# Epsilon as a third triple of the aggregation, and matmuls on zeros in front of the first scores of tiles 20 and 22

## The chip, the cores and the metric

The kernel runs on the 8 cores of one Trainium2 chip. Each core works on one of 8 sequences, with no traffic between cores. The metric is the device time of the slowest core in microseconds (us).

## The reference

Each core gets x, 512 tokens of 128 features, and passes it through four blocks. Each block adds its branch to x and normalises the sum over the 128 features.

```python
def _layernorm(x, axis=-1, eps=1e-05):
    m = jnp.mean(x, axis=axis, keepdims=True)
    v = jnp.var(x, axis=axis, keepdims=True)
    return (x - m) / jnp.sqrt(v + eps)

x = _layernorm(x + attention(x, W_DKV, W_UK, W_UV, W_UQ, W_O))   # causal, 16 heads of 8, keys and values of rank 32
x = _layernorm(x + mlp(x, U1, V1, b1, U2, V2, b2))               # gelu, 512 hidden, matrices of rank 32
x = _layernorm(x + recurrence(x, W_A, W_B, W_C))                 # h = h A^T + x B^T; y = h C^T
x = _layernorm(x + gated(x, w_gate, w_up, w_down))               # silu(gate) * up, 384 hidden, integer weights / 127
```

In the recurrence, A, B and C are first divided by their largest singular value, which ten power iterations estimate. The recurrence over a block of 128 tokens is one sequence.

## The kernel before

All work on a core is written out by hand, as one ordered list for each engine; semaphores tie the lists together. An engine executes its list in order, so an instruction that waits holds up all that stand behind it on its engine.

**Attention** is split into 40 tiles of scores, `s1(k)`, each 128 partitions x 512, ten to a group of four heads. TensorE writes the tiles in three PSUM banks in turn. A tile has a kind ("A", "B" or "C", which blocks of queries and keys it holds), a pair of heads `pp` and a head `u` of the pair. The operands of head `u` sit on partitions 64u to 64u + 49, so a score matmul uses 50 rows in one half of the array, the lower for u = 0 and the upper for u = 1. `mask1(k)` adds the causal mask with two matmuls on 64 rows of the same half. VectorE's `reduce(k)` takes the row maxima of the tile. The maxima go back into the operands, and a second pass, `s2(k)`, makes the scores again, transposed and with the maximum subtracted; ScalarE takes the exponential (line 577), GpSimd masks the diagonal blocks (line 487), and `pv(n, j)` multiplies with the values (line 1022, four heads side by side in the columns of the array, 128 rows each). Tile `s1(k)` waits until `k - 2` tiles have been reduced.

Between the tiles TensorE also makes the products for the spectral norms, `spectral(i)`. Numbers 4 and 5 are six matmuls on few columns each (line 900); number 6 sums the squares (line 931); ScalarE copies them, and GpSimd then takes three groups of square roots (line 459) and goes through a chain of 21 dependent scalings (line 470), sigma and the last product, `spectral(7)`, from which the normalised matrices come.

TensorE's list around tiles 18 to 25 is:

```python
spectral(3); s1(18); max_t(1, 0); s1(19); s1(20); mask1(18)
mask1(19); mask1(20); s2(5); s2(6); s2(7); spectral(4); s1(21); s2(8); mask1(21); s1(22)
mask1(22); s2(9); spectral(5); s2(10); s1(23); mask1(23); s1(24); s2(11); mask1(24); max_t(1, 1)
pv(0, 0); s1(25); s1(26); mask1(25); mask1(26); s2(12); s1(27); mask1(27); spectral(6); pv(0, 1)
```

`keep_warm(bank, n)` (line 814) issues n matmuls on zeros, 128 rows x 512 columns in bf16. It is called in the start phase and in `s1(k)`, between the wait for the bank and the scores, for each k in `WARM_TILES`. The zeros are overwritten by the scores.

**The norms.** For stage s and block i, VectorE does `moments` (line 749, the batch-norm statistics of 128 features: count, mean and count times variance of the even and of the odd elements, six values in all), `aggr` (line 752, which aggregates these two triples into mean and variance) and `eps` (line 755, variance plus epsilon). GpSimd's `root` (line 496) raises to the power -1/2, and VectorE's `norm` (line 758) subtracts the mean and multiplies. Each step waits for the semaphore of the one before. Behind the last `norm` only the store of the output is left.

**Preparation.** VectorE sets some constants at 10 us (lines 664 to 666, `v_aug`, `us`, `max_wide`), right in front of the copy of the first keys (line 668), which the first score matmul (line 958) waits for.

Of the kernel before, what the change touches and what calls it, by code (L numbers as in the profile page):

```python
# [9 lines left out]
ALU = mybir.AluOpType  # L10
# [4 lines left out]
P = 128  # L15
SEQ = 512
BLK = SEQ // P
# [12 lines left out]
EPS_LN = 1e-5  # L30
# [43 lines left out]
SELECTED_ROWS = P  # L74

WARM_START, WARM_FOLD, WARM_HIGH, WARM_MID = 5, 1, 2, 1
WARM_TILES = (12, 14, 16, 18)


SECOND_BANK = ((0, 1), (2, 0))  # L80
# [31 lines left out]
def build_program():  # L112
    nc = bass.Bass("TRN2", target_bir_lowering=False)
# [15 lines left out]
    with ExitStack() as ctx:  # L129
        def sb(name, shape, dt=F32):  # L130
            return ctx.enter_context(nc.sbuf_tensor(name, shape, dt))

        def sem(name):
            return ctx.enter_context(nc.semaphore(name))
# [17 lines left out]
        minus_half = sb("minus_half", [P, 1])  # L152
# [53 lines left out]
        xn = sb("xn", [P, 4, BLK, P])  # L206
        x_t = sb("x_t", [P, 3, BLK, P])
        x_b = sb("x_b", [P, BLK, P])
        stats = sb("stats", [P, 4, BLK, 6])
        mv = sb("mv", [P, 4, BLK, 2])  # L210
        var_eps = sb("var_eps", [P, 4, BLK])
        rstd = sb("rstd", [P, 4, BLK])
        hid = sb("hid", [P, BLK, FC, P])
        low_rank = sb("low_rank", [P, BLK, P])
# [19 lines left out]
        s_vset = sem("vector_constants_set")  # L234
# [54 lines left out]
        s_y = [sem(f"branch_{k}_done") for k in range(4)]  # L289
        s_stats = [sem(f"norm_{k}_stats_ready") for k in range(4)]  # L290
        s_aggr = [sem(f"norm_{k}_moments_ready") for k in range(4)]
        s_eps = [sem(f"norm_{k}_variances_ready") for k in range(4)]
        s_root = [sem(f"norm_{k}_inverse_deviations_ready") for k in range(4)]
        s_norm = [sem(f"norm_{k}_done") for k in range(4)]
        s_tp = [sem(f"norm_{k}_transposed") for k in range(3)]
# [63 lines left out]
        BRANCH = ((B[1], B[2], B[3], B[4]),) + 3 * ((B[3], B[4], B[3], B[4]),)  # L359
# [5 lines left out]
        def state(level, q, back=0):  # L365

            first = PAD + q * P - back
            return h_sb[:, level, first:first + P]
# [42 lines left out]
        def _(pool):  # L411
# [31 lines left out]
            def hi(n, pp):  # L443
                pool.wait_ge(s_max, NT * n + S1_TILES_OF_PAIR[pp])
                nc.gpsimd.tensor_copy(split_max(n, pp, 0), maxima(n, pp))._wait_ge(s_comb, 2 * n + pp + 1).then_inc(s_mhi[2 * n + pp], 1)

            def lo(n, pp):
                nc.gpsimd.tensor_tensor(split_max(n, pp, 1), maxima(n, pp), split_max(n, pp, 0),
                                        ALU.subtract)._wait_ge(s_mhi[2 * n + pp], 1).then_inc(s_mlo[2 * n + pp], 1)
# [11 lines left out]
            def gains():  # L461
                pool.wait_ge(s_se, 2)
                nc.gpsimd.tensor_tensor(root_gain[:, :], gain[:, :], halves[:, 0:1], ALU.pow)._wait_ge(s_const, 8).then_inc(s_gain, 1)
                nc.gpsimd.tensor_scalar(eps_scaled[:, :], root_gain[:, :], EPS_NORM, None, ALU.mult)._wait_ge(s_gain, 1).then_inc(s_gain, 1)
# [25 lines left out]
            def dequant(c):  # L490

                nc.gpsimd.tensor_scalar(wf[:, c, :], wi[:, c, :], DEQUANT, None, ALU.mult)._wait_ge(s_wi, 16).then_inc(s_wf, 1)

            def root(stage, i):

                nc.gpsimd.tensor_tensor(rstd[:, stage, i:i + 1], var_eps[:, stage, i:i + 1], minus_half[:, :],  # L496
                                        ALU.pow)._wait_ge(s_eps[stage], i + 1).then_inc(s_root[stage], 1)
            hi(0, 1); lo(0, 1); gains(); dequant(4); dequant(6); dequant(7); hi(1, 0); lo(1, 0); dequant(3);
            dequant(5); dequant(1); dequant(8); dequant(2); mask(0, 0); hi(1, 1); lo(1, 1); mask(0, 1);
            mask(0, 3); mask(0, 2); odd_products(); even_products(); dequant(0); roots(1); roots(2);  # L500
# [141 lines left out]
        def _(dve):  # L642
            v = nc.vector
# [19 lines left out]
                v.tensor_tensor(parts[:, PARTS * which + 2, :], rest[:, which, :], parts[:, PARTS * which + 1, :], ALU.subtract)._wait_ge(s_mid, which + 1).then_inc(s_low, 1)  # L663
            v.memset(v_aug[:, :, :, HD:HD + 1], 1.0).then_inc(s_vset, 1)
            v.memset(us[:, :, 0:1], 1.0 / P ** 0.5).then_inc(s_vset, 1)
            v.memset(max_wide[:, :, :, :].rearrange("p q i c -> p (q i c)").bitcast(F32), 0.0).then_inc(s_vset, 1)
            dve.wait_ge(s_minus, 3)
            v.tensor_scalar(qk[:, 0, 1, :], bank_s2[:, 2, :], minus_rows[:, :], None, ALU.add)._wait_ge(s_place, 2).then_inc(s_k0[0], 1)  # L668
# [67 lines left out]
            def last_ctx_recip(half):  # L736

                c = LAST_CTX[half][:, 0:2 * P].rearrange("p (k h c) -> p k h c", k=2, h=HPQ)
                v.reciprocal(rsum[:, (QUADS - 1) % 2, 2 * half:2 * half + 2, :], c[:, :, :, HD])._wait_ge(s_lct, half + 1).then_inc(s_rs, 1)
# [6 lines left out]
                                ALU.mult)._wait_ge(s_rs, n + half + 1).then_inc(s_cn, 1)  # L746

            def moments(stage, i):
                v.bn_stats(stats[:, stage, i, :], BRANCH[stage][i][:, 0:P])._wait_ge(s_y[stage], i + 1).then_inc(s_stats[stage], 1)  # L749

            def aggr(stage, i):
                v.bn_aggr(mv[:, stage, i, :], stats[:, stage, i, :])._wait_ge(s_stats[stage], i + 1).then_inc(s_aggr[stage], 1)

            def eps(stage, i):
                v.tensor_scalar(var_eps[:, stage, i:i + 1], mv[:, stage, i, 1:2], EPS_LN, None, ALU.add)._wait_ge(s_aggr[stage], i + 1).then_inc(s_eps[stage], 1)  # L755

            def norm(stage, i):
                v.tensor_scalar(xn[:, stage, i, :], BRANCH[stage][i][:, 0:P], mv[:, stage, i, 0:1], rstd[:, stage, i:i + 1],  # L758
                                ALU.subtract, ALU.mult)._wait_ge(s_root[stage], i + 1).then_inc(s_norm[stage], 1)

            def copy_t(stage, i):
                v.tensor_copy(x_t[:, stage, i, :], TRANSPOSED[i % 2][:, 0:P])._wait_ge(s_tp[stage], i + 1).then_inc(s_tc[stage], 1)

            def copy_b(i):

                if i == 0:
                    dve.wait_ge(s_late, 16 * LATE)
                v.tensor_scalar(x_b[:, i, :], TRANSPOSED[i % 2][:, 0:P], b2[:, :], None, ALU.add)._wait_ge(s_tp[0], i + 1).then_inc(s_xb, 1)

            def copy_power(k):  # L770
                v.tensor_copy(pw[:, k, :, :], POWER[:, 0:2 * P].rearrange("p (i c) -> p i c", i=2))._wait_ge(s_pwd, k + 1).then_inc(s_pw, 1)

            def add(k, q):


                v.tensor_tensor(state(k + 1, q), STATE[q][:, 0:P], state(k, q), ALU.add)._wait_ge(s_level[q], k + 1).then_inc(s_state[q], 1)  # L776

            def product(i):
                up = UP[i % 2][:, 0:HID].rearrange("p (c n) -> p c n", c=HC)
                dve.wait_ge(s_sil, i + 1)  # L780
                v.tensor_tensor(hid2[:, i, :, :], up, sil[:, i, :, :], ALU.mult)._wait_ge(s_up, i + 1).then_inc(s_hid2, 1)
# [8 lines left out]
            ctx_recip(1); ctx_norm(1); copy_ctx(2); ctx_recip(2); ctx_norm(2)  # L790
            copy_last_ctx(0); copy_last_ctx(1); last_ctx_recip(0); last_ctx_norm(0)
            last_ctx_recip(1); last_ctx_norm(1); copy_power(1); moments(0, 0); moments(0, 1); aggr(0, 0); aggr(0, 1)
            eps(0, 0); eps(0, 1); copy_power(2); moments(0, 2); norm(0, 0); moments(0, 3); norm(0, 1); copy_t(0, 0)
            aggr(0, 2); aggr(0, 3); eps(0, 2); copy_t(0, 1); copy_power(3); eps(0, 3); norm(0, 2); copy_b(0)
            copy_b(1); norm(0, 3); copy_t(0, 2); copy_b(2); copy_t(0, 3); copy_b(3); moments(1, 0); aggr(1, 0)
            eps(1, 0); norm(1, 0); moments(1, 1); aggr(1, 1); eps(1, 1); moments(1, 2); norm(1, 1); aggr(1, 2)
            eps(1, 2); moments(1, 3); norm(1, 2); aggr(1, 3); eps(1, 3); add(0, 0); norm(1, 3); add(1, 0); add(0, 1)
            add(2, 0); add(1, 1); add(0, 2); add(3, 0); add(2, 1); add(0, 3); add(1, 2); add(4, 0); add(3, 1)
            add(1, 3); add(2, 2); add(5, 0); add(4, 1); add(2, 3); add(3, 2); add(6, 0); add(5, 1); add(3, 3)
            add(4, 2); moments(2, 0); add(6, 1); aggr(2, 0); add(4, 3); add(5, 2); eps(2, 0); add(7, 1); add(5, 3)  # L800
            add(6, 2); norm(2, 0); moments(2, 1); add(6, 3); add(7, 2); aggr(2, 1); eps(2, 1); add(7, 3); add(8, 2)
            norm(2, 1); add(8, 3); moments(2, 2); aggr(2, 2); eps(2, 2); product(0); norm(2, 2); moments(2, 3)
            aggr(2, 3); eps(2, 3); product(1); norm(2, 3); moments(3, 0); aggr(3, 0); eps(3, 0); norm(3, 0)
            moments(3, 1); aggr(3, 1); eps(3, 1); product(2); norm(3, 1); product(3); moments(3, 2); aggr(3, 2)
            eps(3, 2); moments(3, 3); aggr(3, 3); eps(3, 3); norm(3, 2); norm(3, 3)

        @block.tensor
        def _(pe):
            mm, tr = nc.tensor.matmul, nc.tensor.transpose

            def keep_warm(bank, n):

                for _ in range(n):
                    mm(bank, warm[:, :], warm[:, :].unsqueeze(1).to_broadcast([P, BLK, P]), start=True, stop=True)
# [121 lines left out]
            def s1(k):  # L936
# [17 lines left out]
                dst = bank_s1[:, k % 3, :]  # L954
                if k in WARM_TILES:
                    keep_warm(dst, 1)
# [340 lines left out]
```

## Time and profile before

| | us |
|---|---|
| median of 3 runs | 100.14 (99.96 to 100.28) |
| the profiled execution | 100.14 |
| its span on the slowest core, core 4 | 98.6 |
| spans of the eight cores | 97.4 to 98.6 |
| TensorE busy (matmul) | 91.4 (93%) |
| VectorE busy | 69.0 (70%) |
| ScalarE busy | 52.7 (53%) |
| GpSimd busy | 45.0 (46%) |

The span goes from the first to the last instruction of a core; what lies around it (1.5 us) belongs to the time as well. In the rows PE is TensorE, PEld its weight load, DVE VectorE, ACT ScalarE, POOL GpSimd; L12 is line 12 of the kernel. Matmul durations in a timeline are those of single instructions with their pipeline, so neighbours overlap; the distance from one start to the next tells more.

### The profile page before, as it was taken

Reading aid. Unit: us, or ns where it says so; the run is one execution under the profiler, and the core shown is the slowest. Engines: PE = TensorE matmul, PEld = TensorE weight load, DVE = VectorE, ACT = ScalarE, POOL = GpSimd, SP = SyncE. Lnnn points to the kernel's source line nnn. Section 1 sums busy time; section 2 is a strip of 40 time slices with the busy share of each in tenths; the row PEclk is TensorE's granted clock in tenths of the full one; section 3 lists DMA queues with packets and bytes.
Section 4 is the critical chain, followed back from the end, with each engine's and each line's share of the span. In section 5 each row is a group of like instructions: output and inputs, shape, how many; then the busy total and the mean of one; then the engine's idle time right before and its main releaser. Section 6 shows DMA issues by size and latency. Waiting matters only on the chain.

```text
span 98.6 us, 2428 instructions; the slowest of 8 cores (97.4 to 98.6 us)
## 1 busy us (share of the span) xinstructions
PE 91.4 (93%) x807; PEld 60.8 (62%) x807; DVE 69.0 (70%) x215; ACT 52.7 (53%) x124; POOL 45.0 (46%) x106
## 2 busy tenths in 40 slices
PE   4899899999999999999999799999999999999940
PEld 1332445476768245435345258788789999999940
DVE  3878789988739749989422234994547799886861
ACT  3147663583548727968979487137866800413200
POOL 6505991013897719998897700440242002233240
PEclk9999999999999579999999999999999999999997
DMA  0452765043000000000120000000000000000001
GB/s 0 153 137 82 123 90 75 9 121 125 5 0 8 0 2 4 7 2 0 51 38 0 0 0 0 7 0 0 0 0 0 10 0 0 0 0 7 27 27 53
DMA packets 2787, 2.86 MB, mean 29 GB/s; under 512 B 856, under 2 KB 2232, under 8 KB 2776
## 3 DMA queue, kind: packets, MB, share of 16 engines
q1 hardware_dynamic: 2344, 2.06, 9.1%
q0 software_dynamic: 288, 0.40, 2.0%
q10 hardware_dynamic: 144, 0.26, 0.7%
q8 instruction: 7, 0.11, 0.5%
q14 instruction: 4, 0.03, 0.1%
HBM read 1.64 MB, written 0.26 MB: 19 GB/s over the span
## 4 chain that ended last, share of the span: by engine, by line
PE 63%; POOL 18%; DVE 6%; issue 5%; DMA 3%; ACT 2%; POOLq 1%
POOL scales L470 7%; PE bank_s L1196 5%; POOL probs L487 5%; PE bank_s L1157 4%; POOL nrm L459 3%; PE bank_ctx L1022 3%; PE bank_misc L900 3%; DMA w<-w_in 3%; PE bank_s L822 3%; PE bank_s L1206 3%; PE bank_s L958 2%; PE bank_misc L1196 2%; PE bank_s L1113 2%; PE bank_misc L1142 2%; PE bank_s L1096 2%
## 5 line engine op out<-in xcount | busy, mean ns | idle before, releaser
L577 ACT ACTIVATE probs<-bank_s 128x512 f32<-128x512 f32 x40 | 21.7, 597 | 6.7 <-PE bank_s L1000 3.1
L496 POOL TENSOR_TENSOR rstd<-var_eps,minus_half 128x1 f32<-128x1 f32 x16 | 8.8, 551 | 31.0 <-DVE var_eps L755 30.8
L690 DVE TENSOR_REDUCE row_max<-bank_s 128x4 f32<-128x512 f32 x16 | 10.6, 686 | 2.4 <-PE bank_s L980 2.4
L1022 PE MATMUL bank_ctx<-probs,v_aug 128*9 128x512 f32 (+3 forms) x128 | 11.9, 462 | 0.0
L688 DVE TENSOR_REDUCE row_max<-bank_s 128x1 f32<-128x512 f32 x16 | 10.3, 683 | 1.3 <-PE bank_s L980 1.3
L758 DVE TENSOR_SCALAR xn<-bank_s,mv,rstd 128x128 f32<-128x128 f32 x16 | 6.5, 407 | 2.3 <-POOL rstd L496 2.2
L979 PE MATMUL bank_s<-causal_x,ident_x 64*128 64x256 bf16 (+1 forms) x40 | 8.0, 260 | 0.0
L487 POOL TENSOR_SCALAR_AFFINE_SELECT probs<-probs 128x512 f32<-128x512 f32 x12 | 7.5, 632 | 1.0 <-ACT probs L577 1.0
L470 POOL TENSOR_SCALAR scales<-scales,eps_scaled,nrm 3x1 f32<-3x1 f32 x20 | 6.7, 334 | 1.6
L749 DVE BATCH_NORM_STATS2 stats<-bank_s 128x6 f32<-128x128 f32 x16 | 4.7, 296 | 3.5 <-PE bank_s L1106 2.9
L608 ACT ACTIVATE hid<-bank_s,b 128x128 f32<-128x128 f32 x16 | 4.5, 376 | 4.8 <-PE bank_s L1157 4.8
L1196 PE MATMUL bank_s<-h_sb,pw 128*128 128x128 f32 x42 | 6.9, 276 | 0.0
L692 DVE TENSOR_REDUCE row_max<-bank_s 128x2 f32<-128x512 f32 x8 | 5.3, 684 | 2.0 <-PE bank_s L980 2.0
L776 DVE TENSOR_TENSOR h_sb<-bank_s,h_sb 128x128 f32<-128x128 f32 x24 | 6.3, 290 | 0.6 <-PE bank_s L1196 0.5
L980 PE MATMUL bank_s<-causal_x,ident_x 64*128 64x128 bf16 (+1 forms) x40 | 6.7, 210 | 0.0
L429 POOL DMA_DIRECT2D qk<-parts x6 | 4.0, 798 | 4.9 <-ACT parts L515 4.9
L822 PE MATMUL bank_s<-parts,sel 128*128 128x512 bf16 x21 | 5.7, 379 | 0.2 <-DVE parts L663 0.2
L1196 PEld LDWEIGHTS bank_s<-h_sb,pw 128*128 128x128 f32 x42 | 5.7, 191 | 0.0
L958 PE MATMUL bank_s<-qk 50*128 50x512 bf16 x16 | 5.4, 406 | 0.3 <-DVE qk L668 0.3
L459 POOL TENSOR_TENSOR nrm<-nsq,halves 3x7 f32<-3x7 f32 x3 | 4.4, 1489 | 2.4 <-ACT nsq L515 2.4
L997 PE MATMUL bank_s<-qk 50*128 50x512 bf16 x16 | 5.1, 392 | 0.0
L960 PE MATMUL bank_s<-qk 50*128 50x384 bf16 x16 | 4.8, 328 | 0.1
(211 smaller groups left out, 231.7 us busy)
## 6 DMA issues: line engine op xcount, KB each, us to landing
wi<-wi_in SPq DMA_DIRECT2D x1, 576.0 KB, 5.4
wabc<-wabc_in SPq DMA_DIRECT2D x1, 384.0 KB, 3.3
qk<-parts SPq DMA_DIRECT2D x6, 64.0 KB
qk<-parts POOLq DMA_DIRECT2D x6, 64.0 KB, 4.2
xT<-xT_in ACTq DMA_DIRECT2D x1, 256.0 KB, 3.6
out<-xn SPq DMA_DIRECT2D x4, 64.0 KB, 1.5
qk<-max_rows SPq DMA_DIRECT2D x12, 2.0 KB
w<-w_in SPq DMA_DIRECT2D x1, 80.0 KB, 3.1
```

Source lines behind the costliest of these rows:

```text
L459: nc.gpsimd.tensor_tensor(nrm[:, cols], nsq[:, cols], halves[:, cols], ALU.pow)._wait_ge(s_spr, 6).then_inc(s_po, 1)
L470: nc.gpsimd.tensor_scalar(scales[:, k:k + 1], before, eps_scaled[:, :], nrm[:, k:k + 1], ALU.mult, ALU.add)._wait_ge(s_po, k + 3).then_inc ...
L487: nc.gpsimd.affine_select(out=blk, in_=blk, compare_op=ALU.is_ge, fill=0.0, base=0, pattern=[[0, HPQ], [1, P]], channel_multiplier=-1)._wa ...
L496: nc.gpsimd.tensor_tensor(rstd[:, stage, i:i + 1], var_eps[:, stage, i:i + 1], minus_half[:, :], ALU.pow)._wait_ge(s_eps[stage], i + 1).th ...
L577: nc.scalar.activation(prob_tile(n, kind, pp, u), bank_s2[:, k % 3, :], ACT.Exp, scale=SCALE)._wait_ge(s_s2, k + 1).then_inc(s_exp, 1)
L688: best = v.tensor_reduce(row_max[:, n, FIRST_MAX + 3, pp, u:u + 1], scores, AX_X, ALU.max)
L690: best = v.tensor_reduce(row_max[:, n, 0:THIRDS + 1, pp, u], scores.rearrange("p (t c) -> p t c", c=P), AX_X, ALU.max)
L822: return mm(bank, sel[0:SELECTED_ROWS, w, part, p, :], parts[0:SELECTED_ROWS, PARTS * w + part, :], start=(part == 0), stop=(part == PARTS ...
L958: mm(dst, operand(0, n, pp, u, 3 * P, SEQ), operand(1, n, pp, u, 0, SEQ), start=True, stop=False)
L979: mm(blocks, picked(u, 0), causal_x[rows, HALF * u:HALF * u + P].unsqueeze(1).to_broadcast([HALF, nb, P]), start=False, stop=False)
L1022: last = mm(bank_ctx[32 * h:32 * h + HD + 1, j * P:SEQ], v_aug[:, j, HPQ * n + h, :], prob_block(n, j, h), start=(j == 0), stop=(j == KEY_ ...
L1196: mm(STATE[q][:, 0:P], mT, state(at, q, d), start=True, stop=True)._wait_ge(s_state[q], k + 1).then_inc(s_level[q], 1)
```

## The change

It has two parts that share nothing.

Epsilon goes into the aggregation. The statistics get three more values for each block, a third triple: count 0, mean 0, and 128 times epsilon in the place of count times variance. Two memsets write them once, in VectorE's list among the constants. `aggr` reads nine values and so gives the variance plus epsilon; `eps` goes, 16 calls of it, with its tile and semaphores; `root` waits for `aggr` and reads its result. The first `aggr` waits for the memsets (the semaphore of VectorE's constants at 5).

`WARM_TILES` gets 20 and 22: one matmul on zeros each in front of the scores of these tiles.

```diff
-WARM_TILES = (12, 14, 16, 18)
+WARM_TILES = (12, 14, 16, 18, 20, 22)
...
-        stats = sb("stats", [P, 4, BLK, 6])
+        stats = sb("stats", [P, 4, BLK, 9])
         mv = sb("mv", [P, 4, BLK, 2])
-        var_eps = sb("var_eps", [P, 4, BLK])
...
-                nc.gpsimd.tensor_tensor(rstd[:, stage, i:i + 1], var_eps[:, stage, i:i + 1], minus_half[:, :],
-                                        ALU.pow)._wait_ge(s_eps[stage], i + 1).then_inc(s_root[stage], 1)
+                nc.gpsimd.tensor_tensor(rstd[:, stage, i:i + 1], mv[:, stage, i, 1:2], minus_half[:, :],
+                                        ALU.pow)._wait_ge(s_aggr[stage], i + 1).then_inc(s_root[stage], 1)
...
             v.memset(us[:, :, 0:1], 1.0 / P ** 0.5).then_inc(s_vset, 1)
+            v.memset(stats[:, :, :, 6:8], 0.0).then_inc(s_vset, 1)
+            v.memset(stats[:, :, :, 8:9], P * EPS_LN).then_inc(s_vset, 1)
...
-                v.bn_stats(stats[:, stage, i, :], BRANCH[stage][i][:, 0:P])._wait_ge(s_y[stage], i + 1).then_inc(s_stats[stage], 1)
+                v.bn_stats(stats[:, stage, i, 0:6], BRANCH[stage][i][:, 0:P])._wait_ge(s_y[stage], i + 1).then_inc(s_stats[stage], 1)
...
             def aggr(stage, i):
+
+                if (stage, i) == (0, 0):
+                    dve.wait_ge(s_vset, 5)
                 v.bn_aggr(mv[:, stage, i, :], stats[:, stage, i, :])._wait_ge(s_stats[stage], i + 1).then_inc(s_aggr[stage], 1)
-
-            def eps(stage, i):
-                v.tensor_scalar(var_eps[:, stage, i:i + 1], mv[:, stage, i, 1:2], EPS_LN, None, ALU.add)._wait_ge(s_aggr[stage], i + 1).then_inc(s_eps[stage], 1)
```

In VectorE's list every call of `eps` is left out; the order of the rest is the same.

## Rows read from the trace of the kernel before

**Rows 1.** Span and mean granted clock of two cores.

```profile
core 0: 97.8 us, clock 1.000
...
core 4: 98.6 us, clock 0.976
```

**Rows 2.** TensorE in stretches, core 4: stretch, length, busy (count), clock, DMA.

```profile
30.00:33.00 3.00, 3.00 (x36) 0.90 0.04 7
97.00:98.30 1.30, 0.00 (x0) 0.59 0.29 87
```

**Rows 3.** The same for core 2.

```profile
30.00:33.00 3.00, 3.00 (x36) 0.98 0.03 7
97.00:98.30 1.30, 0.00 (x0) 0.78 0.17 51
```

**Rows 4.** Timeline of TensorE, core 4: start, duration, instruction.

```profile
32.83 1.97 PE L1022 MATMUL bank_ctx<-probs,v_aug 128*9 128x512 f32 x8
```

**Rows 5.** Timeline of TensorE, core 2.

```profile
32.67 1.81 PE L1022 MATMUL bank_ctx<-probs,v_aug 128*9 128x512 f32 x8
```

**Rows 6.** Timelines of TensorE and GpSimd, core 0.

```profile
12.18 0.39 PE L958 MATMUL bank_s<-qk 50*128 50x512 bf16 x2 [0.29 <-DVE qk L668]
...
33.40 1.07 PE L1022 MATMUL bank_ctx<-probs,v_aug 128*9 128x512 f32 x8
...
35.96 1.51 POOL L459 TENSOR_TENSOR nrm<-nsq,halves 3x7 f32<-3x7 f32 x1 [0.88 <-ACT nsq L515]
```

**Rows 7.** The chain that ended last, core 4: start, length, what.

```profile
10.60 0.68 DVE qk L668
...
11.41 0.39 PE bank_s L958 x2
...
36.70 2.76 POOL nrm L459 x2
...
94.77 0.17 DVE var_eps L755
...
95.00 0.55 POOL rstd L496
...
95.64 0.59 POOLq L129
```

**Rows 8.** Timeline of TensorE, core 6: tiles 14, 19, 20 and 22.

```profile
22.64 0.21 PE L980 MATMUL bank_s<-causal_x,ident_x 64*128 64x128 bf16 x1
22.79 0.39 PE L814 MATMUL bank_s<-warm 128*128 128x512 bf16 x1
23.11 0.39 PE L964 MATMUL bank_s<-qk 50*128 50x256 bf16 x2
...
29.05 0.33 PE L960 MATMUL bank_s<-qk 50*128 50x384 bf16 x1
29.06 0.39 PE L958 MATMUL bank_s<-qk 50*128 50x512 bf16 x1
29.23 0.22 PE L961 MATMUL bank_s<-qk 50*128 50x128 bf16 x1
29.28 0.28 PE L979 MATMUL bank_s<-causal_x,ident_x 64*128 64x256 bf16 x2
...
31.03 0.19 PE L980 MATMUL bank_s<-causal_x,ident_x 64*128 64x64 bf16 x1
31.09 0.32 PE L960 MATMUL bank_s<-qk 50*128 50x384 bf16 x1
```

**Rows 9.** Timeline of VectorE, core 4, the constants.

```profile
9.96 0.11 DVE L664 MEMSET v_aug<- 128x64 f32 x1
10.02 0.06 DVE L665 MEMSET us<- 128x3 f32 x1
```

**Rows 10.** Timeline of VectorE, core 4, the last aggregation.

```profile
95.22 0.18 DVE L752 BATCH_NORM_AGGREGATE mv<-stats 128x2 f32<-128x6 f32 x1
```

**Rows 11.** TensorE in a stretch beyond the end, core 0.

```profile
97.00:99.40 2.40, 0.00 (x0) 0.95 0.03 8
```

More of the change, by code:

```diff
@@ L291, in build_program @@
         s_aggr = [sem(f"norm_{k}_moments_ready") for k in range(4)]
-        s_eps = [sem(f"norm_{k}_variances_ready") for k in range(4)]
         s_root = [sem(f"norm_{k}_inverse_deviations_ready") for k in range(4)]
@@ L792, in _ @@
             last_ctx_recip(1); last_ctx_norm(1); copy_power(1); moments(0, 0); moments(0, 1); aggr(0, 0); aggr(0, 1)
-            eps(0, 0); eps(0, 1); copy_power(2); moments(0, 2); norm(0, 0); moments(0, 3); norm(0, 1); copy_t(0, 0)
-            aggr(0, 2); aggr(0, 3); eps(0, 2); copy_t(0, 1); copy_power(3); eps(0, 3); norm(0, 2); copy_b(0)
+            copy_power(2); moments(0, 2); norm(0, 0); moments(0, 3); norm(0, 1); copy_t(0, 0)
+            aggr(0, 2); aggr(0, 3); copy_t(0, 1); copy_power(3); norm(0, 2); copy_b(0)
@@ L795, in _ @@
             copy_b(1); norm(0, 3); copy_t(0, 2); copy_b(2); copy_t(0, 3); copy_b(3); moments(1, 0); aggr(1, 0)
-            eps(1, 0); norm(1, 0); moments(1, 1); aggr(1, 1); eps(1, 1); moments(1, 2); norm(1, 1); aggr(1, 2)
-            eps(1, 2); moments(1, 3); norm(1, 2); aggr(1, 3); eps(1, 3); add(0, 0); norm(1, 3); add(1, 0); add(0, 1)
+            norm(1, 0); moments(1, 1); aggr(1, 1); moments(1, 2); norm(1, 1); aggr(1, 2)
+            moments(1, 3); norm(1, 2); aggr(1, 3); add(0, 0); norm(1, 3); add(1, 0); add(0, 1)
@@ L798, in _ @@
             add(2, 0); add(1, 1); add(0, 2); add(3, 0); add(2, 1); add(0, 3); add(1, 2); add(4, 0); add(3, 1)
             add(1, 3); add(2, 2); add(5, 0); add(4, 1); add(2, 3); add(3, 2); add(6, 0); add(5, 1); add(3, 3)
-            add(4, 2); moments(2, 0); add(6, 1); aggr(2, 0); add(4, 3); add(5, 2); eps(2, 0); add(7, 1); add(5, 3)
-            add(6, 2); norm(2, 0); moments(2, 1); add(6, 3); add(7, 2); aggr(2, 1); eps(2, 1); add(7, 3); add(8, 2)
-            norm(2, 1); add(8, 3); moments(2, 2); aggr(2, 2); eps(2, 2); product(0); norm(2, 2); moments(2, 3)
@@ L803, in _ @@
-            aggr(2, 3); eps(2, 3); product(1); norm(2, 3); moments(3, 0); aggr(3, 0); eps(3, 0); norm(3, 0)
-            moments(3, 1); aggr(3, 1); eps(3, 1); product(2); norm(3, 1); product(3); moments(3, 2); aggr(3, 2)
-            eps(3, 2); moments(3, 3); aggr(3, 3); eps(3, 3); norm(3, 2); norm(3, 3)
+            add(4, 2); moments(2, 0); add(6, 1); aggr(2, 0); add(4, 3); add(5, 2); add(7, 1); add(5, 3)
+            add(6, 2); norm(2, 0); moments(2, 1); add(6, 3); add(7, 2); aggr(2, 1); add(7, 3); add(8, 2)
@@ L807, in _ @@
+            norm(2, 1); add(8, 3); moments(2, 2); aggr(2, 2); product(0); norm(2, 2); moments(2, 3)
+            aggr(2, 3); product(1); norm(2, 3); moments(3, 0); aggr(3, 0); norm(3, 0)
+            moments(3, 1); aggr(3, 1); product(2); norm(3, 1); product(3); moments(3, 2); aggr(3, 2)
+            moments(3, 3); aggr(3, 3); norm(3, 2); norm(3, 3)
         @block.tensor
```

## Prediction

> **What bounds the kernel now.** I read the page, the clocks of the cores, the chain of waits, and then the timelines of several cores side by side. The page is that of core 4; the reader should see in [rows 1] that this core had a span of 98.6 us at a mean clock of 0.976, while core 0 kept the full clock and took 97.8 us. Five cores (2 to 5 and 7) look like core 4, three (0, 1, 6) like core 0.
>
> The five have one dip. In [rows 2, 3] the mean clock over 30 to 33 us is 0.90 on core 4 and 0.98 on core 2. A level of 0.5 (1.2 GHz) in place of 1.0 (2.4 GHz) gives the instant of the fall: 33 - 3 x 0.10 / 0.5 = 32.40 us on core 4 and 33 - 3 x 0.02 / 0.5 = 32.88 us on core 2. TensorE was busy for all 3.00 us before: it ran score tiles on 50 rows, masks on 64 rows and products of a few columns. The first product of probabilities and values starts at 32.83 us on core 4 and 32.67 us on core 2 [rows 4, 5], so the fall came 0.43 us ahead of it on core 4, and 0.21 us after it began on core 2.
>
> What a dip costs: from that product to the first square root of the spectral norms GpSimd needs 35.96 - 33.40 = 2.56 us on core 0 [rows 6] and 36.70 - 32.83 = 3.87 us on core 4 [rows 4, 7], 1.31 us more. From the first score matmul it is 35.96 - 12.18 = 23.78 us against 36.70 - 11.41 = 25.29 us, 1.51 us more. Behind the square roots everything is a fixed distance: 98.6 - 36.7 = 61.9 us on core 4, 97.8 - 36.0 = 61.8 us on core 0. So whatever TensorE loses before that point is lost at the end, and the slowest core is one that dips.
>
> **The warm matmul of tile 20.** The score matmuls use half of the rows, and two that sit in different halves run at once: tile 19 starts at 29.05 us and tile 20 at 29.06 us [rows 8]. The matmul on zeros uses all 128 rows and is put just between these two. It can start only when tile 19 is through, and tile 20 only behind it. From the last part of tile 19 at 29.23 us: the earlier warm matmul of tile 14 began 0.15 us after the last short matmul ahead of it (22.64 to 22.79), and the next one began 0.32 us later (22.79 to 23.11). So tile 20 starts at 29.23 + 0.15 + 0.32 = 29.70 us instead of 29.06. The masks of tiles 18 to 20 stand behind it in the queue, in the same half as tile 20; they follow it by the 0.22 us at which they followed it before (29.06 to 29.28), at 29.92 us instead of 29.28. Cost: 0.64 us, of which half is the lost overlap. The lower bound is 0.32 us, one warm matmul to the next instruction, if the overlap were kept. The Trainium skill's page "TensorEngine Tiling (Array Packing)", section "Key Properties", says that a change of tiling mode drains the engine; by that rule this matmul costs more than its own columns, and the 0.15 us and 0.32 us around the one of tile 14 agree.
>
> **The warm matmul of tile 22.** It sits behind the mask of tile 21. That mask started at 31.03 and tile 22 at 31.09 us, 0.06 us later [rows 8]; with a warm matmul between, 22.64 to 23.11 = 0.47 us. Cost 0.47 - 0.06 = 0.41 us; lower bound 0.32 us. I take 0.37 us, between the two. Neither hides: TensorE shows no idle time there [rows 2], and VectorE's reductions, queued behind the masks, slide with them. Together 0.64 + 0.37 = 1.01 us before the product at 32.83, and so before the square roots; from 0.64 to 1.05 us.
>
> **The two new memsets.** They sit in VectorE's queue in front of the memset of max_wide and the first key copy, whose end releases the first score matmul at 11.41 us [rows 7, 9]. The small memsets beside them take 0.06 and 0.11 us, and the second starts 0.06 us after the first. Two make 0.12 to 0.2 us. The copy stands at 10.60 in the chain right behind these memsets, so I let them count in full: 0.12 us, with 0.05 (the copy waits for TensorE as well, and may have some slack) and 0.2 as bounds. The wait for five such memsets at the first aggregation is for work long done: nothing.
>
> **Sixteen additions of epsilon less.** An addition takes 0.17 us, and the root behind it starts 0.23 us after it [rows 7]. Up to the last matmul TensorE bounds the MLP and recurrence stages, so 14 of the 16 are worth nothing, or little: in the first norm the copies of the powers of A and the order on VectorE hold the rest, 0.06 us at most; I take 0.04. At the end it counts: the last inverse root starts at 95.64 us, behind the one before it, which started at 95.00. That one comes 0.23 us earlier, and the last aggregation (95.22, 0.18 us) [rows 10] releases the last root at about 95.48 us (0.18 us and the 0.08 us that lie between an end and the next engine's start), 0.16 us earlier. The aggregation reads nine values instead of six; no row shows that; I take nothing for it, and its bounds are nothing and half of the aggregation's 0.18 us. Sum -0.20 us; bounds -0.02 and -0.46 us (0.23 us in full in both places).
>
> **The dip.** The rise of the clock and its beat come before the first edit acts, at 10 us, and so do not move; the work does. Here is what I hold decisive. Core 4 fell again at 98.3 - 1.3 x 0.41 / 0.5 = 97.23 us, core 2 at 98.3 - 1.3 x 0.22 / 0.5 = 97.73 us, 64.8 us after the first fall on both. Core 0 fell at 99.4 - 2.4 x 0.05 / 0.5 = 99.16 us [rows 11]; taken back by 64.8 us, its instant is at 34.3 us, 0.9 us inside its product with all 128 rows at work. I read this as why it was spared. The changed kernel has that product 0.12 + 1.01 = 1.13 us later, at 34.53 us, with the instant 0.2 us ahead of it: between core 4 (0.43 ahead) and core 2 (0.21 inside), both of which dip. One matmul on zeros lies in the stretch of thin work just before, the other well ahead of it, and the stretch became no shorter. So the dip stays, and it reaches the late cores. The Trainium skill's page "TensorE: Matmul & The Clock Gate", section "What's actually happening", says that the monitor runs freely and doesn't restart with a kernel; the unequal instants of cores 2 and 4 agree, and by it other executions have other instants.
>
> **Sum for core 0:** 97.8 + 1.01 + 0.12 - 0.20 + 1.4 (a dip, between 1.31 and 1.51) = 100.1 us of span. The profiled execution took 100.14 us with a span of 98.6, so 1.5 us lie around it, and it equals the median of the runs shown. Predicted 101.6 us.
>
> **The rivals.**
> 1. The dip stays on the cores that have it, but the late cores are spared. Core 4: 98.6 + 0.93 = 99.5 us, so 101.05 us; with the low bounds of the warm matmuls 98.6 + 0.64 + 0.05 - 0.20, so 100.6 us. It speaks for this that two matmuls on zeros do add work, and that the shift may be smaller than 1.13 us. Against it: between 0.21 us (core 2, which dips) and 0.9 us (core 0, which is spared) no row here decides, and the shift carries core 0 across the whole of that.
> 2. The dip goes on every core, but the matmuls on zeros cost what I say. Then core 0 is the slowest: 97.8 + 0.93 = 98.7 us, so 100.3 us, no difference that can be told. For it speaks that no core dips in the stretches where the present four sit.
> 3. Faster: the dip goes and the warm matmuls cost little, because tile 20's overlap survives and VectorE's reductions, not TensorE, set the pace from 29 us on. With 0.32 us in all, 97.8 + 0.32 + 0.05 - 0.20 = 98.0 us, so 99.5 us. It decides from a total cost of warm matmuls and memsets below 0.7 us, and only if no core of eight dips. Against it: TensorE's full busy time and the pair at 29.05 and 29.06.
>
> **Chances.** My forecast 0.42, rival 1 0.28, rival 2 0.15, rival 3 0.15. A measurement of this kernel tells about 0.3%, 0.3 us. Faster is rival 3, 0.15; same is rival 2, 0.15; slower is the rest, 0.70. The range goes from rival 2 with a little under it, 100.0, to the forecast with a dip of 1.51 us and the high bounds, 102.0 us. The forecast's own range is 101.2 to 102.0.
>
> **What would show it.** Cores that keep the full clock in the changed kernel should be few, and the late starters (first score matmul near 12.2 us) should dip. In a core at full clock the start of tile 20 lies 0.6 us behind that of tile 19, not at its side; the product starts 22.2 us after the first score matmul instead of 21.2. The first score matmul comes 0.1 us later after the same early part. The last root starts 0.1 us after the last aggregation's end. I am wrong if every core shows 1.000 up to its end, or if the product comes less than 0.6 us later.

## The result, and the profile after

The changed kernel takes 101.53 us (median of 4 runs, 101.44 to 101.63), the kernel before 100.15 us beside it (99.96 to 100.28): ratio 1.014, 95% interval 1.0125 to 1.0155. It is slower by 1.4 us, for the reason forecast (a clock dip that now reaches cores that start late), though not every term had its size. An execution in which one die is slowed, or that takes over 1.5% longer than the fastest of its kernel, is left out of every ratio and every count of dips here. The profiled execution took 101.44 us, 1.5 us more than its span, as before.

The page of the slowest core, core 6 (last line: line of the kernel, engine, operation, out<-in, count; busy and mean ns; idle before and what ended it):

```profile
span 99.9 us, 2419 instructions; the slowest of 8 cores (96.9 to 99.9 us)
...
PE 93.0 (93%) x809; PEld 61.4 (62%) x809; DVE 66.9 (67%) x201; ACT 52.6 (53%) x124; POOL 44.7 (45%) x106
...
PEclk9999999999999859999999999999999999999998
...
L494 POOL TENSOR_TENSOR rstd<-mv,minus_half 128x1 f32<-128x1 f32 x16 | 8.7, 549 | 30.6 <-DVE mv L755 30.5
```

The busy times barely moved. The digits 8 and 5 in the clock's line are the dip, in the two slices of 2.5 us from 32.5 us on. The roots now wait for `mv` itself. By core, to be read beside [rows 1]:

```profile
core 0: 99.3 us, clock 0.976
core 1: 99.3 us, clock 0.976
core 2: 99.4 us, clock 0.979
core 3: 98.9 us, clock 1.000
core 4: 99.3 us, clock 0.977
core 5: 96.9 us, clock 0.997
core 6: 99.9 us, clock 0.978
core 7: 98.3 us, clock 1.000
```

Five cores dip. Core 5 started early (first score matmul at 10.72 us, the others at 11.55 to 12.70) and is out of it. In the executions compared, 5, 3 and 4 of the eight cores dip, and the slowest is each time one of them. That is hardly more than before (3.2 on average, below). What changed is how late a core that dips may start: its first score matmul is at 12.28 us here (core 6) and was at 11.47 us at the latest before (core 2). TensorE on core 6 in stretches (stretch, length, busy (count), clock, DMA), which answers to [rows 2]:

```profile
29.00:34.00 5.00, 5.00 (x48) 1.00 0.02 4
...
34.12:37.56 3.44, 3.44 (x26) 0.50 0.01 1
37.56:38.60 1.04, 1.04 (x19) 1.00 0.00 0
```

The clock falls to 1.2 GHz at 34.12 us, out of a stretch in which TensorE was never idle, and is back at 37.54. What it costs is seen from two cores side by side. Core 6, which dips, TensorE and GpSimd, to be read beside [rows 4, 7]:

```profile
12.28 0.39 PE L958 MATMUL bank_s<-qk 50*128 50x512 bf16 x2 [0.29 <-DVE qk L668]
...
34.62 1.97 PE L1022 MATMUL bank_ctx<-probs,v_aug 128*9 128x512 f32 x8
...
38.47 1.51 POOL L457 TENSOR_TENSOR nrm<-nsq,halves 3x7 f32<-3x7 f32 x1 [2.34 <-ACT nsq L513]
```

Core 7, which does not, with the tiles 19 to 22 (it answers to [rows 6, 8]):

```profile
12.12 0.39 PE L958 MATMUL bank_s<-qk 50*128 50x512 bf16 x2 [0.29 <-DVE qk L668]
...
29.30 0.33 PE L960 MATMUL bank_s<-qk 50*128 50x384 bf16 x1
29.47 0.22 PE L961 MATMUL bank_s<-qk 50*128 50x128 bf16 x1
29.62 0.39 PE L814 MATMUL bank_s<-warm 128*128 128x512 bf16 x1
29.94 0.39 PE L958 MATMUL bank_s<-qk 50*128 50x512 bf16 x1
29.95 0.28 PE L979 MATMUL bank_s<-causal_x,ident_x 64*128 64x256 bf16 x1
...
31.97 0.38 PE L814 MATMUL bank_s<-warm 128*128 128x512 bf16 x1
32.28 0.33 PE L960 MATMUL bank_s<-qk 50*128 50x384 bf16 x1
...
34.25 1.07 PE L1022 MATMUL bank_ctx<-probs,v_aug 128*9 128x512 f32 x8
...
36.85 1.51 POOL L457 TENSOR_TENSOR nrm<-nsq,halves 3x7 f32<-3x7 f32 x1 [0.89 <-ACT nsq L513]
```

From first score matmul to first square root core 7 needs 24.73 us (22.13 to the product, 2.60 behind it), core 6 needs 26.19. A dip costs 1.46 us. At full clock the same stretch was 23.78 us before [rows 6], so the matmuls on zeros cost 0.95 to 0.97 us. Tile 20 now starts 0.64 us behind tile 19, and its warm matmul sits 0.15 us behind the last of tile 19 and 0.32 us ahead of tile 20, to the hundredth what the matmul of tile 14 showed.

The constants on VectorE, core 6 (compare [rows 9] and the copy in [rows 7]):

```profile
10.83 0.11 DVE L662 MEMSET v_aug<- 128x64 f32 x1
...
10.90 0.09 DVE L664 MEMSET stats<- 128x32 f32 x1
10.94 0.07 DVE L665 MEMSET stats<- 128x16 f32 x1
11.04 0.48 DVE L666 MEMSET max_wide<- 128x512 f32 x1
11.45 0.69 DVE L668 TENSOR_SCALAR qk<-bank_s,minus_rows 128x512 bf16<-128x512 f32 x1
```

From the first of them to the first score matmul: 12.28 - 10.83 = 1.45 us, and 11.41 - 9.96 = 1.45 us before. The two memsets cost nothing. The copy starts 0.62 us behind the start of the first memset, 0.06 us more than before, but takes 0.69 us where it took 0.75, so it ends 1.31 us behind that memset in both kernels. Why it is shorter isn't shown.

The end of the chain of waits on core 6 (start, length, what), the answer to the last lines of [rows 7] and to [rows 10]:

```profile
96.01 0.20 DVE mv L755
...
96.28 0.55 POOL rstd L494
...
96.92 0.59 POOLq L129
...
97.53 0.41 DVE xn L758
```

The last aggregation runs 96.68 to 96.88 us, and the last root is released at 96.92, right behind it: it no longer waits for the root ahead. From the last matmul's end to the start of the last norm it is 1.23 us on every core, 1.41 before. In the first norm the chain of before ran like this on core 4:

```profile
62.37 0.22 DVE mv L752 x2
62.58 0.19 DVE var_eps L755 x2
62.77 0.33 DVE pw L771
63.10 0.20 DVE stats L749
63.32 0.41 DVE xn L758
```

The second copy of powers (`pw`) stood behind the two additions, and the norm behind that. After, `aggr` and `eps` are not on the chain at all (core 6):

```profile
64.30 0.42 DVE pw L771
64.72 0.20 DVE stats L749
64.93 0.31 DVE xn L758
```

From `spectral(7)` to the first matmul of the MLP it is 7.82 us on every core where it was 8.00.

### The profile page after: what moved, and what is told of

Read it like the earlier page. It is cut to its first block, busy times and chain, and to the rows that moved or that the text cites. A ratio compares the mean times of both kernels' runs of the same rounds, so it can differ in the third digit from the quotient of the medians.

```text
span 99.9 us, 2419 instructions; the slowest of 8 cores (96.9 to 99.9 us)
## 1 busy us (share of the span) xinstructions
PE 93.0 (93%) x809; PEld 61.4 (62%) x809; DVE 66.9 (67%) x201; ACT 52.6 (53%) x124; POOL 44.7 (45%) x106
## 4 chain that ended last, share of the span: by engine, by line
PE 65%; POOL 17%; DVE 4%; issue 4%; DMA 3%; ACT 2%; POOLq 1%
POOL scales L468 7%; PE bank_s L1196 5%; POOL probs L485 5%; PE bank_s L1157 4%; POOL nrm L457 3%; PE bank_ctx L1022 3%; PE bank_misc L900 3%; DMA w<-w_in 3%; PE bank_s L822 3%; PE bank_s L1206 3%; PE bank_s L958 2%; PE bank_misc L1196 2%; PE bank_misc L1142 2%; PE bank_s L1113 2%; PE bank_s L1096 2%
## 5 line engine op out<-in xcount | busy, mean ns | idle before, releaser
L494 POOL TENSOR_TENSOR rstd<-mv,minus_half 128x1 f32<-128x1 f32 x16 | 8.7, 549 | 30.6 <-DVE mv L755 30.5
```

What stands on the lines that cost most here:

```text
L494: nc.gpsimd.tensor_tensor(rstd[:, stage, i:i + 1], mv[:, stage, i, 1:2], minus_half[:, :], ALU.pow)._wait_ge(s_aggr[stage], i + 1).then_in ...
```

## The experiments

In what follows, the instant of a core is the time at which its clock would fall or falls: on every core with this dip it lies 27.3 us behind the profiler's first record of its granted clock (core 6: 6.82 and 34.12 us; where a run shows another fall, the text says so). For a spared core the same sum is taken. What speaks for it is the fall near the end, which all eight cores of the kernel before, spared or not, show 92.16 us behind that first record (core 0: 7.02 and 99.18 us; core 4: 5.07 and 97.23 us), and so do cores 3 and 7 of the changed kernel. In some other runs cores with an instant 1 us or more inside the product show it 3.4 us sooner, so for those the sum is less sure. Instants are given against the place of the first product of probabilities and values at full clock, minus for ahead of it. Dips are counted over the executions compared; the kernel before has 3.2 dipped cores of 8 (23 executions; in 20 of these the slowest core was a dipped one).

**Epsilon alone.**

```diff
-WARM_TILES = (12, 14, 16, 18, 20, 22)
+WARM_TILES = (12, 14, 16, 18)
```

> The epsilon part alone, no matmuls on zeros added. From the two traces: 0.17 us less between the last spectral product and the first hidden matmul, 0.18 us less behind the last matmul, nothing at the start. Theory: the dips stay as in the kernel before, so 100.15 - 0.37 = 99.8 us, ratio 0.996. Rival (the three extra values or the two memsets eat the gain): 100.15 us, ratio 1.000.

Measured: 99.82 us, ratio 0.997 (0.9956 to 0.9985), 3.9 dips. Product 21.21 us after the first score matmul, as before. In the profiled execution core 3 with its instant at +0.51 is spared and core 2 at -0.14 dips.

The epsilon part is a gain of 0.3 us; what makes the change slow is the other part.

**Matmuls on zeros alone.** The kernel before with

```diff
-WARM_TILES = (12, 14, 16, 18)
+WARM_TILES = (12, 14, 16, 18, 20, 22)
```

> The two matmuls on zeros alone, epsilon as before. Theory: all of the loss and the forgone gain, 101.53 + 0.37 = 101.9 us, ratio 1.0175; the slowest core is one at about 0.977 of the clock. Rival (the loss belongs to the epsilon part or to both together): nearer to 101.2 us or below.

Measured: 101.89 us, ratio 1.0187 (1.0163 to 1.021), 5.4 dips; product at 22.12 us. It is 0.36 us above the whole change: the parts add.

**Tile 22 alone, tile 20 alone** (with epsilon).

```diff
-WARM_TILES = (12, 14, 16, 18, 20, 22)
+WARM_TILES = (12, 14, 16, 18, 22)
```

> Epsilon and the matmul on zeros of tile 22 alone. Theory: it costs 0.46 us of TensorE's time, and the work slides by this only, so the latest starters escape the dip: 99.8 + 0.46 = 100.3 us, up to 100.5 us if a core of the middle is reached. Rival (only inserted work counts, and the two matmuls cost half of the loss of 1.7 us each): 99.8 + 0.87 = 100.65 us.

Measured: 100.25 us, ratio 1.0023 (1.0007 to 1.0039), 4.1 dips. The product slides by 0.34 us to 21.55, and 0.05 more is lost behind it; 100.25 - 99.82 = 0.43 us is about that.

```diff
-WARM_TILES = (12, 14, 16, 18, 20, 22)
+WARM_TILES = (12, 14, 16, 18, 20)
```

> Epsilon and the matmul on zeros of tile 20 alone. Theory: it costs 0.50 us (the pair of tiles 19 and 20 is split), 99.8 + 0.50 = 100.3 us, up to 100.6 us. With the run of tile 22 alone: the two losses add up to about 1.0 us, less than the 1.7 us of both together, because only together do they carry the late cores into the dip. Rival (inserted work only): 100.65 us.

Measured: 101.06 us, ratio 1.0099 (1.0077 to 1.012), 6.8 dips. Both expectations were too low. The product comes at 21.85 us, 0.64 later: 0.51 us ahead of `spectral(4)`, as expected, and 0.13 more ahead of `spectral(5)`. The other 0.6 us of the 1.24 us over epsilon alone (101.06 - 99.82) is the dip on late cores. Only one core keeps its clock, and the slowest has its instant at +0.05, which without the slide of 0.64 us would be +0.69, a place at which no core of a profiled execution here dipped:

```profile
core 0: 98.6 us, clock 1.000
...
core 5: 99.6 us, clock 0.980
```

Core 0 has its instant at +0.58; core 3 at +0.25 still dips here, where with tile 22's matmul in place (the run above) cores at +0.19 to +0.23 are spared. So tile 22's matmul on zeros does trim the dangerous stretch at its late side, which the prediction had at nothing, and tile 20's doesn't.

**The pair kept whole:** the matmul on zeros ahead of tile 19, so that tiles 19 and 20 still start together.

```diff
-WARM_TILES = (12, 14, 16, 18, 20, 22)
+WARM_TILES = (12, 14, 16, 18, 19, 22)
```

> As the changed kernel, but the first of the two new matmuls on zeros stands in front of tile 19 and no longer between tiles 19 and 20. Theory: the pair stays whole, tile 20 starts beside tile 19 again, and the matmul costs about 0.31 us and not 0.50 us: 101.53 - 0.2 = 101.3 us. Rival (the pair never ran at once in a way that matters): 101.5 us and the product at the same distance from the first score matmul, 22.1 us.

Measured: 100.95 us, ratio 1.008 (1.006 to 1.0101), 4.8 dips. The product comes at 21.87 us, 0.26 us sooner than in the whole change and 0.32 us later than with tile 22 alone: ahead of the pair the new matmul costs one matmul to the next and no more, and the other 0.26 us, not quite half of tile 20's cost, was the lost overlap. The time falls by 0.58 us against the whole change, where I had expected 0.2. Of that 0.26 us is the path. Where the rest comes from isn't shown: the dips are not fewer (4.8 against 4.0), but in the profiled execution the latest core that dips starts at 12.07 us and not at 12.28, which may be chance.

**More zeros inside the stretch.**

```diff
-WARM_TILES = (12, 14, 16, 18, 20, 22)
+WARM_TILES = (12, 14, 16, 18, 22, 23, 24)
```

> Epsilon and three matmuls on zeros within the thin stretch, in front of tiles 22, 23 and 24, none in front of 20. They cost 1.1 to 1.3 us. Theory A (the dip follows from the thin stretch right before the product, so full-height matmuls there take it away): no core dips, the latest starter sets the time, 97.8 - 0.37 + 1.2 = 98.6 us of span, 100.1 us. Theory B (only where the work stands against the core's instant matters): the dip stays, 101.6 to 101.9 us.

Measured: 102.66 us, ratio 1.025 (1.0221 to 1.0279). Both readings are too low. The two further matmuls cost 0.6 us each (product at 22.78 us). They do clear the near end, it seems: four cores with their instants 0.44 to 0.59 us ahead of the product keep 1.000, where cores 0 and 4 of the changed kernel dip at 0.64 and 0.51 us ahead. But the product has slid, and instants further ahead now lie in the thin work. Cores 0 and 3 (1.2 and 1.5 us ahead) even lose more:

```profile
33.00:41.00 8.00, 8.00 (x58) 0.57 0.01 2
```

That is core 0: 8.00 x (1 - 0.57) / 0.5 = 6.9 us at the low level, about twice that of core 6 above.

**The first square root sooner** (with epsilon, without 20 and 22).

```diff
-            mask(0, 3); mask(0, 2); odd_products(); even_products(); dequant(0); roots(1); roots(2);
+            mask(0, 3); odd_products(); even_products(); mask(0, 2); dequant(0); roots(1); roots(2);
...
-            exp(9); exp(10); bounce(1, 1); exp(11); exp(12); copy_spectral(6); bounce(2, 0); exp(13); exp(14);
+            exp(9); exp(10); bounce(1, 1); exp(11); copy_spectral(6); exp(12); bounce(2, 0); exp(13); exp(14);
...
-            pv(0, 0); s1(25); s1(26); mask1(25); mask1(26); s2(12); s1(27); mask1(27); spectral(6); pv(0, 1);
+            pv(0, 0); spectral(6); s1(25); s1(26); mask1(25); mask1(26); s2(12); s1(27); mask1(27); pv(0, 1);
```

> Epsilon alone, and the spectral product of the squared norms issued right behind the first product of probabilities and values, its GpSimd and ScalarE parts moved ahead to match. GpSimd's chain starts 1 us earlier. Theory: TensorE waited 0.57 us for that chain's end, and this much is won and no more, then TensorE itself bounds the stretch: 99.8 - 0.5 = 99.3 us, ratio 0.991. Rival (a mask on GpSimd now waits for its exponentials inside the chain): 99.8 us.

Measured: 99.68 us, ratio 0.9958 (0.994 to 0.9976), 2.9 dips. The rival held. The roots start 0.85 us sooner after the product, and the chain from them to sigma takes 20.84 us instead of 19.71, since the masks that GpSimd does in between now wait for the exponentials. GpSimd on core 0 of this kernel:

```profile
35.17 2.98 POOL L457 TENSOR_TENSOR nrm<-nsq,halves 3x7 f32<-3x7 f32 x2 [0.41 <-ACT nsq L513]
39.07 0.64 POOL L485 TENSOR_SCALAR_AFFINE_SELECT probs<-probs 128x512 f32<-128x512 f32 x1 [0.93 <-ACT probs L575]
```

The wait that was taken away came back as another, dearer one: at full clock the kernel is 0.28 us longer. That its time is still 0.14 us below epsilon alone (on another chip) goes with one dipped core fewer of eight, which I didn't test by itself.

**A slide without any new matmul on zeros:** epsilon, and two memsets that hold back the first key copy.

```diff
             v.memset(max_wide[:, :, :, :].rearrange("p q i c -> p (q i c)").bitcast(F32), 0.0).then_inc(s_vset, 1)
+            v.memset(hid[:, 0, :, :], 0.0).then_inc(s_vset, 1)
+            v.memset(hid[:, 1, :, :], 0.0).then_inc(s_vset, 1)
```

> Epsilon alone, and two memsets of 512 values more on VectorE before the first key copy, so that all work from the first score matmul on starts about 0.9 us later and no matmul on zeros is added. It tells the sliding apart from the matmuls. Theory: the late cores slide into the dip as in the changed kernel, and the slowest core pays both: 97.8 - 0.37 + 0.9 + 1.4 = 99.7 us of span, 101.2 us; at most one or two cores keep the full clock. Rival (the late cores were spared for another reason): 98.6 - 0.37 + 0.9 = 99.1 us, 100.65 us.

Measured: 101.83 us in one execution, so no ratio. In three others, of 106.4 to 106.7 us, one or two cores had a mean clock of 0.914 and spans near 105 us. The kernel before had such a core too (0.915, 106.9 us), in one execution of nine in another run; that it came in three of four here is not explained. The scores start 1.02 us later after the same early part, and the product follows them by the old 21.17 us. All eight cores dip, with their instants from -0.84 to +0.03:

```profile
core 0: 99.5 us, clock 0.979
...
core 3: 100.3 us, clock 0.980
...
core 5: 98.9 us, clock 0.977
```

The slide alone is 1.02 us; 101.83 - 99.82 = 2.0 us. The rest, 1.0 us, fits the dip on late cores: the latest that dips starts at 13.63 us and is the slowest. This is the cleanest sign that the place of the work against the instants decides, and that no matmul on zeros is needed to bring it about. It is one execution.

**Fewer zeros: the other direction.** All with epsilon.

```diff
-WARM_TILES = (12, 14, 16, 18, 20, 22)
+WARM_TILES = (12, 16, 18)
```

> Epsilon alone, and of the four older matmuls on zeros the one of tile 14 is left out. It took 0.4 us, and the work now slides the other way, 0.4 us earlier against each core's instant. Theory: 99.82 - 0.4 = 99.4 us or a little less, and cores whose fall stood just inside the product's start are now spared. Rival (this matmul keeps the clock up at an earlier place): a second or earlier dip on some cores, 99.8 us or more.

Measured: 99.74 us, ratio 0.9962 (0.9949 to 0.9975), 3.0 dips. The product comes at 21.18 us: the matmul of tile 14 costs 0.03 us, not the third of a microsecond that its neighbours' distances suggest. VectorE's reductions still set the pace there: without the matmul TensorE stands idle for 0.23 us behind one of them (core 5, at 23.96 us).

```diff
-WARM_TILES = (12, 14, 16, 18, 20, 22)
+WARM_TILES = (16, 18)
```

> Epsilon alone, and the matmuls on zeros of tiles 12 and 14 left out. Theory: 99.82 - 0.4 - 0.3 = 99.1 us if no dip comes in the 20s; rival: a dip near 26 us on some core, which costs up to 1.7 us, 100 us or more.

Measured: 99.18 us, ratio 0.9898 (0.9877 to 0.9919), 1.7 dips (in three executions). As expected: the product comes 0.36 us sooner (20.85) and ahead of most instants. In the profiled execution core 6 dips with its instant at +0.11, and the other seven, with instants from +0.44 to +1.70, keep more than 0.99; one of these is core 3, the latest starter:

```profile
core 3: 97.7 us, clock 0.996
...
core 6: 97.5 us, clock 0.980
```

This version beats the kernel before by 1.0% and the changed one by 2.3%.

```diff
-WARM_TILES = (12, 14, 16, 18, 20, 22)
+WARM_TILES = ()
```

> Epsilon alone, and none of the matmuls on zeros in front of score tiles. About 1.3 us of TensorE's work less. Theory: with no such matmul the thin stretch begins with the first spectral products, so nearly every core dips once, some twice or for longer; 99.82 - 1.3 + 0.6 to 1.7 = 99.1 to 100.2 us. Rival (the older matmuls do nothing for the clock): 99.82 - 1.3 = 98.5 us.

Measured: 103.84 us (103.41 to 103.98, 6 executions; no ratio). Every expectation was wrong. At full clock the product does come sooner (20.60 us), and such cores end at 95.6 to 97.4 us. But three cores fall much earlier and stay low; core 4:

```profile
26.28:39.93 13.65, 13.65 (x91) 0.50 0.01 2
```

```diff
-WARM_TILES = (12, 14, 16, 18, 20, 22)
+WARM_TILES = (18,)
```

> Epsilon alone, and of the matmuls on zeros only that of tile 18. Against the run with those of tiles 16 and 18 (99.18 us) it has 0.3 us of TensorE's work less. Theory: each of the older matmuls in the middle 20s keeps the clock up there, so without that of tile 16 some cores fall near 26 us as in the run without any, where the low clock then lasted 13.7 us: 101 us or more. Rival (one is enough): 98.9 us.

Measured: 104.2 us, ratio 1.0408 (1.0384 to 1.0432), 7.0 dips, three cores at 0.93. With the matmul on zeros of tile 16 taken out the clock falls at 26 to 28 us; tile 18's alone doesn't prevent it, and whether tile 16's alone would was not run. So the zeros are not useless here: those of tiles 16 and 18 together hold off a fall that costs some 5 us, those of 12 and 14 hold off nothing beside them, and those of 20 and 22 mostly make things late.

## Why the prediction was right, and where not

The time, the sign and the mechanism came out as forecast; two terms of the sum, a step within a third and one claim about the cores did not.

- **Matmuls on zeros, 1.01 us.** Measured 0.92 before the product and 0.05 behind it, 0.97. Tile 20 is 0.64 us alone and 0.58 beside tile 22, predicted 0.64; tile 22 is 0.28 to 0.34, not 0.37. Rather more than half of tile 20's cost is the matmul's own time and the rest lost overlap, which the run with tile 19 shows. That tile 20's term came out to 0.01 us is in part luck. Tile 20 does start 0.64 us later, but the sum had the masks follow it by 0.22 us, and the first of them now starts at its side (29.95 and 29.94 us on core 7), only 0.42 us later against the first score matmul than before. At `spectral(4)` the delay is 0.51 us; 0.13 us more, which no step of the sum held, is lost ahead of `spectral(5)`. The Trainium skill's page "TensorEngine Tiling (Array Packing)", section "Key Properties", says that a change of tiling mode drains the engine. No run here tells that apart from the plain fact that 128 rows leave no half free: ahead of the pair the full matmul cost 0.31 us, its own distance to the next.
- **Memsets, 0.12 us.** Nothing: 1.45 us before and after. The step that failed is "I let them count in full"; the low bound beside it, 0.05 us, was nearer.
- **Sixteen additions, -0.20 us.** Measured -0.18 in the first norm, -0.18 at the end, -0.37 to -0.39 in all. At the end the step was right (-0.16). In the first norm I took 0.04 where 0.18 lay: I had the copies of powers holding the chain, but the second copy stood behind both additions on VectorE. The rows of before showed it, and the chain of that stretch should have been among those I read. The nine-value aggregation takes 0.20 us against 0.18 [rows 10], near enough nothing.
- **The dip, 1.4 us.** Measured 1.40 to 1.47 us.
- **It reaches the late cores.** Right, and shown by three runs: the slide alone does it to all eight cores; tile 20's slide does it to seven; with 0.36 us less slide (zeros for tiles 16 and 18 alone) the dips fall from 3.9 to 1.7 of 8. In the profiled executions the latest core that dips starts at 11.40 us with epsilon alone, at 11.49 with tile 22, at 12.28 with tile 20 and with both, at 13.63 with the slide alone and at 11.24 with the zeros of tiles 16 and 18 alone. But that few cores would keep the full clock and the late starters dip was too strong: three to five of eight keep it, and the count of dips, 4.0, is that of epsilon alone (3.9). Cores 3 and 7, which started at 12.70 and 12.12 us, were spared at +0.35 and +0.21, the latter the very place at which core 2 dipped before. "The stretch became no shorter" failed by that much: with tile 22's matmul its late end lies between +0.04 and +0.19, without it between +0.25 and +0.44.
- **Core 6 by the terms as measured:** [rows 1] 97.8 + 0.1 (it starts that much later than core 0 did) + 0.97 - 0.39 + 1.43 = 99.9 us, the span shown, where the prediction had 100.1. Memsets, additions and warm matmuls were together 0.12 + 0.19 + 0.04 = 0.35 us too dear; the later start and the dip gave 0.13 back. So 101.6 stands nearer to 101.53 than its terms deserve.
- **The rivals.** That late cores are spared gave 101.05 us; it holds for cores 3 and 7 and fails for core 6. It was a near thing in this execution: without core 6's dip the slowest would be core 2 at 99.4 us, 100.9 us in all. That no core dips, and that the overlap survives, are refuted by the clocks and by tile 20's start.

Three points stay open: why core 5, with its instant 1.4 us ahead, is spared while core 1, 0.8 us ahead, isn't (the rest of the stretch is thin too); why the clock stays low for 3.4 us in some executions and 6.8 or 13.65 us in others; and why the matmuls of tiles 23 and 24 cost 0.6 us each.

## What to carry to other kernels

Where TensorE sets the pace, a matmul on zeros is work on the path: price it by the distance to its neighbours in the trace, and nearly double where it lands between two matmuls that share the array. Where another engine sets the pace it can be free, as that of tile 14 was (0.03 us). Where the clock falls at an instant that the kernel doesn't set, what counts is where the work stands at that instant, so a few tenths of a microsecond of delay can cost a dip on the slowest core, and a few tenths saved can free it. Look at every core's clock, not only at the page's; and test each matmul on zeros by taking it out, as here two of four were worth 0.6 us gone.

## What the runs showed of the hardware

- The fall at 34.12 us on core 6 came out of a stretch with TensorE busy for all of the preceding 5 us. The Trainium skill's page "TensorE: Matmul & The Clock Gate", section "What's actually happening", ties the low level to how busy TensorE has been; here busy time alone doesn't tell it, the work was matmuls on 50 and 64 rows, and 128-row matmuls of 512 columns put between them didn't all act alike: with that of tile 16 beside that of tile 18 no core of a profiled execution fell at 26 to 28 us, while with that of tile 20 seven of eight cores still fell at 31.8 to 34.2 us.
- The low level lasted 3.4 us on core 6, 6.8 us on core 0 of the run with tiles 22 to 24, and 13.65 us on core 4 of the run without any zeros.
- From the first record of a core's clock to this fall it is 27.3 us, and 64.85 us more to the next (core 6: 6.82, 34.12 and 98.98). In the runs without zeros and with tile 18's alone the early falls come 20.5 us behind the first record.
- An aggregation of nine values takes 0.20 us, one of six 0.18 us; memsets of 16 and 32 values per partition 0.07 and 0.09 us.
